# A graph network on one core: unequal-ended edges packed left, the edge sort in 448 tiles, reordered work in layer 1, whole loop bodies in layer 3

## The chip, the core and the metric

The kernel runs on one core of one Trainium2 chip. The core has five engines that run side by side and meet at semaphores: TensorE (PE, with its weight loads as PEld), VectorE (DVE), ScalarE (ACT), GpSimd (POOL) and SyncE (SP, which here only issues transfers). Sixteen DMA engines move data between the chip's memory (DRAM) and the on-chip memory. The metric is the device time of one execution in microseconds (us); lower is better. Steady measurements agree within a fraction of a per cent.

## What is computed

Fifty thousand nodes carry 128 features each. A list of 100000 directed edges holds 50000 drawn ones (25000 pairs in both directions) and one loop on each node; it is sorted by its destination. Four graph layers run one after the other, each followed by a residual sum and a layer norm:

```
x = layernorm(x + relu(segment_sum(x[src], dst) @ W0 * out_degree**-0.5 + b0))
x = layernorm(x + L1(x))   # edge scores by a sigmoid of x[src], x[dst]; sums in both directions, divided by degree; a gate mixes them
x = layernorm(x + L2(x))   # two GraphSAGE convolutions: mean of the neighbours @ A + x @ B
x = layernorm(x + L3(x))   # graph attention with 4 heads: softmax over a node's incoming edges, weighted sum, relu, product
```

Edges whose two ends are equal (all the loops, and the few drawn ones) need no gather: a node's own row is weighted with how many such edges it has (`n_self`). The other 49998 edges have to be brought to the place of their destination, and for layer 1 also to that of their source.

## The kernel before

**Places.** Nodes are cut into 112 groups of 448, each group into 4 windows of 112. Each order (by destination, k = 0, and by source, k = 1) has a table in DRAM with 128 slots for each of the 448 windows, and behind it room for late edges, those that find their window's 128 slots taken. A value in `n_late` tells each later stage whether more than two tiles of 128 late edges are in use; then it runs over all of them.

**Load** (`load_edges`). The edges arrive as 128 partitions of 782 in list order, padded to 784 columns with -1. VectorE works out window and place of each edge in a chain in which each instruction waits for the one before (lines 219 to 232), while SyncE fills both tables in DRAM with filler rows (lines 170 and 171). Line 248 is VectorE's last work here. Then all engines meet at a barrier, which waits for SyncE's transfers too.

**Sort** (`sort_edges`). One step for each of the 784 columns ("tiles" of 128 edges). VectorE makes for both orders a one-hot row of 448 windows per edge (line 335), and one of places for the equal-ended edges (line 337). TensorE adds in PSUM how many edges of a window came before each edge (line 406: three products per order, with masks that ScalarE makes for each tile at lines 311 to 313, in two banks an order), and the count of equal-ended edges (line 416). VectorE reads an edge's own rank out of this (line 346) and works out addresses for 8 tiles at a time (line 385). ScalarE copies what is to be written (line 317), and GpSimd issues for each tile one scattered write into each of the two tables (line 440). A ring of 16 tiles holds addresses and contents; a slot is free once its writes have landed.

**Later stages.** `load_tables` reads the tables back (line 487). Then come, each with an `overflow` pass for late edges, layer 0, layer 1, the two halves of layer 2, layer 3, and `finish`. In each layer every engine runs one program over the 112 groups. Such a program is a list of (lag, function): in step s the functions run in list order, each on group s minus its lag. `steps` unrolls 4 groups (16 tiles in the sort) into a loop body. `octets` unrolls 8, or with `halves=True`, as VectorE has it in layer 3, 4 inside a second loop of two rounds.

**Layer 1's gate.** TensorE makes the gate's product for a group (`gate_product`, lines 1339 and 1340, lag 6, last in its list); ScalarE takes the relu (`relu_gate`, line 1272, lag 6, last but one); in the next step TensorE makes 4 small products (`gate_dots`, line 1346, lag 7), ScalarE the sigmoid (`sigmoid_gate`, line 1278, lag 7, ninth in its list), and VectorE mixes both directions with it (`mix`, line 1218, lag 7, last in its list). All of it goes through one PSUM bank, so `gate_product` of the next group waits for `sigmoid_gate` (line 1339's wait).

## Time and profile before

| | us |
|---|---|
| median of 3 runs | 7729.07 (7725.92 to 7730.43) |
| the profiled execution | 7733.29 |
| its span | 7731.6 |

Busy shares of the span: PE 79%, DVE 73%, ACT 49%, POOL 65%. From the starts of each stage's lines the span divides into load (to 67), sort (67 to 2113), tables (to 2350), layer 0 (about 2360 to 3160), layer 1 (3219 to 4776), layer 2 (4803 to 6270), layer 3 (6280 to 7665) and finish. The shares are averages over stages with different limits, so what an edit is worth has to be read in its own stage: from the waits, and from how often the slowest line repeats.

### The profile page before, as it was taken

The numbers are of one execution on the slowest core, as the hardware profiler recorded it, in microseconds if no ns is written. First come the engines' busy times: TensorE is split into PE (matmuls) and PEld (weight loads), VectorE is DVE, ScalarE is ACT, GpSimd is POOL, SyncE is SP. The second block draws the span as 40 slices with busy tenths as digits, with TensorE's granted clock in tenths as the row PEclk, the third lists the DMA queues.
The fourth block names the chain that finished last, engine by engine and source line by source line (L and its number), as shares of the span: only waits on it lengthen the run. The fifth ranks groups of instructions, "written<-read, shape, count | busy, mean of one in ns | idle before, by whom it ended". The sixth has DMA issues, their size and how long they took to land. (4 is left out here: it accounts for less than half of the span.)

```text
span 7731.6 us, 161873 instructions
## 1 busy us (share of the span) xinstructions
PE 6100.4 (79%) x36928; PEld 4311.6 (56%) x36929; DVE 5658.4 (73%) x21265; ACT 3813.5 (49%) x11776; POOL 4993.9 (65%) x4761
## 2 busy tenths in 40 slices
PE   5666766667456999588888886876999989899996
PEld 2232333223244666466666664776888867676775
DVE  7887887878576999577777775443566669888885
ACT  3444444444204666466666664222566645554553
POOL 4777777777627888476666664776666645444452
PEclk9889888988758999788888887999999989999998
DMA  7000000000006988687888884886899956555553
GB/s 266 29 1 1 1 1 1 1 1 1 6 1 180 271 271 270 189 212 211 215 213 213 211 216 126 238 233 191 240 255 254 254 162 173 151 153 153 153 161 101
DMA packets 694270, 1155.06 MB, mean 149 GB/s; under 512 B 144186, under 2 KB 376986, under 8 KB 694068
## 3 DMA queue, kind: packets, MB, share of 16 engines
q1 hardware_dynamic: 535060, 883.12, 39.3%
q0 software_dynamic: 159008, 269.75, 14.6%
q8 instruction: 65, 1.06, 0.1%
q14 instruction: 137, 1.12, 0.0%
HBM read 758.93 MB, written 393.94 MB: 149 GB/s over the span
## 5 line engine op out<-in xcount | busy, mean ns | idle before, releaser
L406 PE MATMUL ps_rank<-hotw,before_r 128*128 128x448 bf16 x1568 | 630.9, 402 | 569.7 <-DVE hotw L335 567.6
L440 POOL DMA_INDIRECT edges_dst<-carry_r,idx x784 | 768.2, 980 | 324.4 <-issue 224.9
L893 POOL TENSOR_TENSOR l_rstd<-l_rstd,pow 112x4 f32<-112x4 f32 x336 | 427.8, 1273 | 810.1 <-DVE l_rstd L888 803.4
L440 POOL DMA_INDIRECT edges_src<-carry_r,idx x784 | 769.4, 981 | 238.9 <-issue 221.0
L346 DVE CUSTOM_DVE_ANT_0 junk<-hotw,ps_rank 128x448 f32<-128x448 bf16 x1568 | 900.6, 609 | 0.0
L406 PEld LDWEIGHTS ps_rank<-hotw,before_r 128*128 128x128 bf16 x1568 | 166.9, 106 | 929.7 <-DVE hotw L335 821.9
L904 ACT ACTIVATE l_new<-l_res,l_shift,l_rstd 112x128 f32<-112x128 f32 x1344 | 553.6, 493 | 217.7 <-DVE l_shift L898 216.1
L406 PE MATMUL ps_rank<-hotw,after_r 128*128 128x448 bf16 x1564 | 617.1, 395 | 27.2 <-DVE pos L346 24.0
L406 PE MATMUL ps_rank<-hotw,every_r 128*128 128x448 bf16 x1566 | 613.1, 392 | 0.0
L927 POOL DMA_INDIRECT l_rows_in<-heads_rows,l_idx_in x448 | 515.8, 1151 | 133.0 <-issue 126.8
L927 POOL DMA_INDIRECT l_rows_in<-own_rows,l_idx_in x448 | 474.3, 1059 | 170.0 <-issue 148.7
L927 POOL DMA_INDIRECT l_rows_in<-in_x,l_idx_in x448 | 494.4, 1104 | 130.2 <-issue 123.9
L335 DVE TENSOR_SCALAR hotw<-iota_win,win 128x448 bf16<-128x448 f16 x1568 | 541.4, 385 | 0.0
L311 ACT ACTIVATE before_r<-before,other_edge 128x128 bf16<-128x128 bf16 x784 | 314.5, 401 | 458.5 <-PE ps_node L416 426.5
L927 POOL DMA_INDIRECT l2a_rows_in<-x_rows,l2a_idx_in x448 | 435.0, 971 | 140.8 <-issue 128.9
L927 POOL DMA_INDIRECT l_rows_out<-other_rows,l_idx_out x448 | 437.2, 976 | 136.5 <-issue 136.5
L927 POOL DMA_INDIRECT l2b_rows_in<-h_rows,l2b_idx_in x448 | 438.0, 978 | 133.5 <-issue 129.1
L317 ACT ACTIVATE carry_r<-carry 128x4 int32 (+1 forms) x784 | 156.7, 200 | 676.4 <-DMA edges_src<-carry_r,idx 675.6
L1095 PE MATMUL l_ps_tab<-w_L_cat,l_new_t 128*112 128x512 f32 x896 | 471.8, 608 | 3.3 <-ACT l_new_t L1048 3.3
L1339 PE MATMUL l_ps_g<-l_h_t,w_L_w_g 128*128 128x448 f32 x224 | 163.6, 825 | 277.8 <-ACT l_gate L1278 277.8
L1218 DVE SCALAR_TENSOR_TENSOR l_res<-l_res,l_gate,l_rest 112x128 f32<-112x128 f32 x448 | 128.3, 347 | 253.0 <-ACT l_gate L1278 253.0
L416 PE MATMUL ps_node<-hotw,hotp 128*112 128x448 bf16 x784 | 309.9, 395 | 0.0
(426 smaller groups left out, 18681.2 us busy)
## 6 DMA issues: line engine op xcount, KB each, us to landing
state_rows<-l_state SPq DMA_DIRECT2D x112, 469.0 KB, 4.1
heads_rows<-l2b_heads SPq DMA_DIRECT2D x112, 455.0 KB
l_late<-late_dst SPq DMA_DIRECT2D x224, 224.0 KB
x_rows<-l_new SPq DMA_DIRECT2D x224, 224.0 KB, 2.4
own_rows<-l_tab SPq DMA_DIRECT2D x112, 448.0 KB
other_rows<-l_tab SPq DMA_DIRECT2D x112, 448.0 KB
l_other<-other_rows SPq DMA_DIRECT2D x112, 448.0 KB, 6.8
l_own<-own_rows SPq DMA_DIRECT2D x112, 448.0 KB, 8.6
```

Of the source, the lines that this page charges most:

```text
L311: act.activation(before[:, c % M, :], t["before"][:, :], ACT.Copy, scale=keep).then_inc(masks, 1)
L317: act.activation(carry[:, c % RING, :, :].rearrange("p k v -> p (k v)"), t["carry"][:, bass.ds(fix(i, c, RING), 1), :, :].rearrange("p o k ...
L335: dve.tensor_scalar(hotw[:, r, k, :], t["iota_win"][:, :], t["win"][:, k, bass.ds(tile, 1)], None, ALU.is_equal).then_inc(hot, 1)
L346: dve.tensor_tensor_reduce(junk[:, k, :], hotw[:, c % M, k, :], ps_rank[k][c % 2][:, 0:NW], 1.0, 0.0, ALU.mult, ALU.add, pos[:, c % RING, ...
L406: add = lambda part, at: pe.matmul(ps_rank[k][c % 2][:, 0:NW], part[:, at % M, :], hotw[:, at % M, k, :], start=False, stop=True, skip_gro ...
L416: pe.matmul(ps_node[:, 0:NW], hotp[:, r, :], hotw[:, r, 0, :], start=False, stop=False).then_inc(used, 1)
L440: pool.indirect_dma_start(dram["edges"][k], bass.IndirectOffsetOnAxis(ap=idx[:, r, k:k + 1], axis=0), carry[:, r, k, :], None, bounds_chec ...
L893: pool.tensor_tensor(self.rstd[:, b, :], self.rstd[:, b, :], self.t["pow"][0:W, 0:G], ALU.pow).then_inc(self.rstd_ready, 1)
L904: ins = act.activation(out[:, w, :], r[:, w, :], ACT.Identity, scale=self.rstd[:, b, w:w + 1], bias=self.shift[:, b, w:w + 1])
L927: pool.indirect_dma_start(self.rows[:, r, w, :], None, self.table, bass.IndirectOffsetOnAxis(ap=self.idx[:, r, w:w + 1], axis=0)).then_inc ...
L1095: pe.matmul(ps_tab[w][0:W, :], new_t[:, c % 2, w * W:(w + 1) * W], wts["L1_cat"][:, :], start=True, stop=False)
L1339: pe.matmul(ps_g[:, 0:GN], wts["L1_w_g1"][:, 0:D], h_t[0][:, c % 2, :], start=True, stop=False)
```

## The change

The load gains a compaction. Each partition's unequal-ended edges are moved to the left, in order: a scan counts how many equal-ended or padding edges lie before each, and this number of columns is hopped in ten rounds, one for each bit. Only the first 448 columns (`z.cols`) are then sorted. What lies in the other 336 goes straight into the room for late edges: filler, or, if a partition had more than 448 unequal-ended edges, the edges themselves, and then `many` makes `n_late` large. This filler is made for both orders (`rest_fill`) and written by SyncE as pairs of 4-byte numbers, 8 bytes every 16. In the inputs drawn here no partition has more than 415 unequal-ended edges.

The sort runs over 448 tiles. No masks are made any more, since an edge that does not count has no window; ranks need two products per order instead of three, in one bank an order. Equal-ended edges are counted apart, over all 784 columns, 28 for each 16 sorted tiles, by a step function of windows on ScalarE (`self_windows`) and one-hot places on VectorE (`self_places`). Addresses and contents lie in a ring of 32 tiles, freed and copied in batches of 8. ScalarE's and GpSimd's loop bodies there hold 32 tiles, VectorE's 16 inside a loop of two rounds.

Layer 1's three lists are put in another order. In layer 3 VectorE's body holds all 8 groups.

```diff
+        self.cols = self.nt // SELF * RING
@@ load_edges
-            ch(dve.tensor_tensor(t["self_edge"][:, :], val[:, 0, :], val[:, 1, :], ALU.is_equal))
-            ch(dve.tensor_scalar(t["other_edge"][:, :], t["self_edge"][:, :], -1.0, 1.0, ALU.mult, ALU.add))
+            ch(dve.tensor_tensor(same[:, :], val[:, 0, :], val[:, 1, :], ALU.is_equal))
+            ch(dve.scalar_tensor_tensor(t["self_edge"][:, :], val[:, 0, :], 0.0, same[:, :], ALU.is_ge, ALU.mult))
+            ch(dve.tensor_scalar(keep[:, :], same[:, :], -1.0, 1.0, ALU.mult, ALU.add))
+            for k in range(2):
+                ch(dve.tensor_scalar(pairs[:, :, k], val[:, k, :], 0.0, None, ALU.max))
+            ch(dve.memset(tmp[:, 0, :], 0.0))
+            ch(dve.tensor_tensor_scan(before_it[:, :], same[:, :], tmp[:, 0, :], 0.0, ALU.add, ALU.add))
+            ch(dve.tensor_tensor(hops[:, :], before_it[:, :], keep[:, :], ALU.mult))
+            ch(dve.tensor_scalar(left[:, :], before_it[:, NT - 1:NT], -1.0, float(NT), ALU.mult, ALU.add))
+            both = pairs[:, :, :].rearrange("p n k -> p (n k)").bitcast(I32)
+            for b in range(NT.bit_length()):
+                d = 1 << b
+                ch(dve.tensor_scalar(hop[:, :], hops[:, :], d, None, ALU.bitwise_and))
+                ch(dve.copy_predicated(both[:, 0:NT - d], hop[:, d:NT], both[:, d:NT]))
+                ch(dve.scalar_tensor_tensor(hopping[:, :], hop[:, :], 0.0, hops[:, :], ALU.is_gt, ALU.mult))
+                ch(dve.tensor_tensor(hops[:, :], hops[:, :], hopping[:, :], ALU.subtract))
+                ch(dve.tensor_tensor(hops[:, 0:NT - d], hops[:, 0:NT - d], hopping[:, d:NT], ALU.add))
...
+            sp.wait_ge(rest_made, 4)
+            for k in range(2):
+                sp.dma_start(dram["edges"][k][z.listed + P * C:z.entries, :].rearrange("(p c) v -> p c v", p=P), rest_fill[:, :, k, :],
+                             allow_slow_non_contiguous=True).then_inc(init_out, 16)
+            sp.wait_ge(init_out, 96)
@@ sort_edges
-    NW, NT = z.nw, z.nt
+    NW, NT = z.nw, z.cols
-            def mask(i, c):
-                wait(act, used, fix(i, c, RING) - M + 3)
-                keep = t["other_edge"][:, bass.ds(fix(i, c, RING), 1)]
-                act.activation(before[:, c % M, :], t["before"][:, :], ACT.Copy, scale=keep).then_inc(masks, 1)
-                act.activation(after[:, c % M, :], t["after"][:, :], ACT.Copy, scale=keep).then_inc(masks, 1)
-                act.activation(every[:, c % M, :], t["ones"][:, :], ACT.Copy, scale=keep).then_inc(masks, 1)
+            def self_windows(i, c):
+                for m in self_tiles(c):
+                    tile = i.count(c, RING) * SELF + m % SELF
+                    wait(act, self_used, tile - MS + 1)
+                    act.activation(to_win[:, m % MS, :], t["iota_win"][:, :], ACT.Sign, bias=t["past_win"][:, bass.ds(tile, 1)]).then_inc(self_win, 1)
+            rounds(act, [(0, self_windows), (10, carry_on)], 0, NT, QUEUE)
+            rounds(dve, [(2, read_rank), (3, find_late), (FIND, address), (0, one_hot), (0, self_places)], 0, NT, QUEUE, halves=True)
             def ranks(i, c):
-                tile, r = fix(i, c, RING), c % M
-                pe.wait_ge(masks, tile * 3 + 3)
+                tile = fix(i, c, RING)
+                for m in self_tiles(c):
+                    one = i * SELF + m
+                    pe.wait_ge(self_place, one + 1)
+                    pe.wait_ge(self_win, one + 1)
+                    pe.matmul(ps_node[:, 0:NW], at_place[:, m % MS, :], to_win[:, m % MS, :], start=False, stop=False).then_inc(self_used, 1)
-                    wait(pe, taken, (tile - 2) * 2 + k + 1)
-                    if not isinstance(tile, int) or tile >= 2:
-                        add(after, c - 2)
+                    wait(pe, taken, (tile - 1) * 2 + k + 1)
                     if not isinstance(tile, int) or tile >= 1:
-                        add(every, c - 1)
+                        add(t["after"], c - 1)
                     pe.wait_ge(hot, tile * 2 + k + 1)
-                    add(before, c).then_inc(rank, 1)
+                    add(t["before"], c).then_inc(rank, 1)
             def send(i, c):
+                r, b = c % QUEUE, i.count(c, BATCH)
+                if c % BATCH == 0:
+                    if not isinstance(b, int) or b >= 2:
+                        pool.wait_ge(sent[r // BATCH - 2], (i.count(c - 2 * BATCH, QUEUE) + 1) * SENT)
+                        pool.sem_inc(freed, 1)
+                    wait_then_step(pool, place, b + 1, step)
+                    wait_then_step(pool, carried, b + 1, step)
@@ layer1
-            steps(dve, [(4, weigh), (8, lambda i, c: norm.shifts(dve, i, c)), (3, lambda i, c: edge_dots(i, c, 0)),
-                        (3, lambda i, c: edge_dots(i, c, 1)), (1, place), (5, difference), (3, own_part), (7, mix)], 0, z.ng, NRING)
+            steps(dve, [(4, weigh), (7, mix), (3, lambda i, c: edge_dots(i, c, 0)), (3, lambda i, c: edge_dots(i, c, 1)),
+                        (8, lambda i, c: norm.shifts(dve, i, c)), (3, own_part), (5, difference), (1, place)], 0, z.ng, NRING)
-            steps(act, [(3, own_scores), (5, lambda i, c: copy_h(i, c, 0)), (5, lambda i, c: copy_h(i, c, 1)), (4, lambda i, c: means(i, c, 0)),
-                        (3, sigmoid), (4, lambda i, c: means(i, c, 1)), (2, copy_turned), (8, normalize), (7, sigmoid_gate), (6, relu_gate),
-                        (0, list_edges)], 0, z.ng, NRING)
+            steps(act, [(5, lambda i, c: copy_h(i, c, 0)), (7, sigmoid_gate), (3, own_scores), (5, lambda i, c: copy_h(i, c, 1)),
+                        (4, lambda i, c: means(i, c, 0)), (3, sigmoid), (4, lambda i, c: means(i, c, 1)), (2, copy_turned), (8, normalize),
+                        (6, relu_gate), (0, list_edges)], 0, z.ng, NRING)
-            steps(pe, [(3, lambda i, c: spread_windows(i, c, 0)), (3, lambda i, c: spread_windows(i, c, 1)), (5, lambda i, c: turn_h(i, c, 0)),
-                       (4, lambda i, c: add_up(i, c, 0)), (5, lambda i, c: turn_h(i, c, 1)), (4, lambda i, c: add_up(i, c, 1)), (7, gate_dots),
-                       (2, turn), (6, gate_product)], 0, z.ng, NRING)
+            steps(pe, [(5, lambda i, c: turn_h(i, c, 0)), (3, lambda i, c: spread_windows(i, c, 0)), (7, gate_dots),
+                       (3, lambda i, c: spread_windows(i, c, 1)), (4, lambda i, c: add_up(i, c, 0)), (5, lambda i, c: turn_h(i, c, 1)),
+                       (4, lambda i, c: add_up(i, c, 1)), (2, turn), (6, gate_product)], 0, z.ng, NRING)
@@ layer3
-            octets(dve, [(5, edge_logits), (3, split_terms), (6, weigh), (4, lambda i, c: largest(i, c, (0, 1))), (7, lambda i, c: divide(i, c, 0)),
+            rounds(dve, [(5, edge_logits), (3, split_terms), (6, weigh), (4, lambda i, c: largest(i, c, (0, 1))), (7, lambda i, c: divide(i, c, 0)),
                         (11, lambda i, c: norm.shifts(dve, i, c)), (6, own_loops), (4, lambda i, c: largest(i, c, (2, 3))), (4, tops),
-                        (7, lambda i, c: divide(i, c, 1)), (9, residual), (2, place)], 0, z.ng, halves=True)
+                        (7, lambda i, c: divide(i, c, 1)), (9, residual), (2, place)], 0, z.ng, LONG)
```

## Rows read from the trace of the kernel before

**Rows 1.** The page: the span.

```profile
span 7731.6 us, 161873 instructions
```

**Rows 2.** The page's costliest groups: the sort's scattered writes, and idle time before them.

```profile
L440 POOL DMA_INDIRECT edges_dst<-carry_r,idx x784 | 768.2, 980 | 324.4 <-issue 224.9
...
L440 POOL DMA_INDIRECT edges_src<-carry_r,idx x784 | 769.4, 981 | 238.9 <-issue 221.0
```

**Rows 3.** Timeline (start, duration, us): first and last scattered write, then the next stage.

```profile
91.71 1.14 POOL L440 DMA_INDIRECT edges_dst<-carry_r,idx  x1 [85.78 <-ACT carry_r L317]
...
2105.93 0.98 POOL L440 DMA_INDIRECT edges_src<-carry_r,idx  x1 [0.30 <-issue]
...
2113.81 0.36 SPq L487 DMA_DIRECT2D tb_tab<-edges_dst  x1
```

**Rows 4.** Waits in the sort, 300 to 1900 us: total us, times, longest.

```profile
DVE idx L385 <- DMA edges_src<-carry_r,idx: 302.4, 77, 4.1
```

**Rows 5.** Timeline of VectorE in the sort, one tile.

```profile
1601.87 0.58 DVE L335 TENSOR_SCALAR hotw<-iota_win,win 128x448 bf16<-128x448 f16 x2
1602.37 0.30 DVE L337 TENSOR_SCALAR hotp<-iota_w,place,self_edge 128x112 bf16<-128x112 f16 x1
1602.59 0.61 DVE L346 CUSTOM_DVE_ANT_0 junk<-hotw,ps_rank 128x448 f32<-128x448 bf16 x1
...
1603.67 0.83 DVE L335 TENSOR_SCALAR hotw<-iota_win,win 128x448 bf16<-128x448 f16 x2
```

**Rows 6.** Timeline of VectorE in the load.

```profile
37.75 0.98 DVE L220 TENSOR_TENSOR self_edge<-edge_ends 128x784 f32<-128x784 f32 x1
38.76 0.57 DVE L221 TENSOR_SCALAR other_edge<-self_edge 128x784 f32<-128x784 f32 x1
...
46.98 1.79 DVE L227 SCALAR_TENSOR_TENSOR edge_ends<-edge_quo,edge_ends 128x1568 f32<-128x1568 f32 x1
...
58.53 0.42 DVE L236 TENSOR_TENSOR att_tmp<-w_L_W,w_L_att_src 128x256 f32<-128x256 f32 x1
...
64.95 1.12 DVE L248 COPY bias<-bias_part 1x768 bf16<-1x768 bf16 x3
```

**Rows 7.** DMA view, 2117.45 to 2118.15 us: reads of 8-byte pieces.

```profile
DMA packets 493, 0.03 MB, mean 36 GB/s; under 512 B 487, under 2 KB 487, under 8 KB 493
```

**Rows 8.** Timeline of SyncE's queue: two issues, of 256 and 128 pieces.

```profile
28.40 3.48 SPq L166 DMA_DIRECT2D w_L_w_g<-in_L_gnn_w_g  x1
...
33.32 0.43 SPq L166 DMA_DIRECT2D w_L_b_e<-in_L_gnn_b_e  x1
```

**Rows 9.** Layer 1, 3400 to 4600 us: busy us by engine, granted clock, DMA share, GB/s.

```profile
3400.00:4600.00 1200.00, 977.04 (x5675) 740.38 (x5676) 929.74 (x3556) 813.65 (x2568) 825.30 (x800) 0.88 0.81 213
```

**Rows 10.** Waits in layer 1, 3400 to 4600 us.

```profile
ACT l_gate_hid L1272 <- PE l_ps_g L1340: 270.9, 89, 3.5
...
DVE l_res L1218 <- ACT l_gate L1278: 199.2, 89, 2.5
...
POOL l_rstd L893 <- DVE l_rstd L888: 132.5, 86, 2.0
```

**Rows 11.** Timeline of layer 1: ScalarE's gate and scores, TensorE's gate product.

```profile
3805.68 0.28 ACT L1278 ACTIVATE l_gate<-l_ps_g,w_L_b_g 112x4 f32<-112x4 f32 x1
3809.47 0.64 ACT L1272 ACTIVATE l_gate_hid<-l_ps_g,w_L_b_g_col 128x448 f32<-128x448 f32 x1 [3.51 <-PE l_ps_g L1340]
...
3815.25 0.32 ACT L1250 ACTIVATE l_score<-l_dot,w_L_b_e 128x8 f32<-128x8 f32 x1
...
3806.10 1.83 PE L1339 MATMUL l_ps_g<-l_h_t,w_L_w_g 128*128 128x448 f32 x2 [2.53 <-ACT l_gate L1278]
```

**Rows 12.** Waits in layer 3, 6650 to 7450 us.

```profile
DVE l_logit L1674 <- issue: 65.9, 15, 9.3
```

**Rows 13.** DMA queues (packets, MB, share): layer 3, 6587 to 6688 us.

```profile
q14 instruction: 5, 0.04, 0.1%
```

**Rows 14.** DMA queues, the sort, 300 to 1900 us: the only one listed.

```profile
q0 software_dynamic: 39840, 1.04, 1.9%
```

More of the change, by code:

```diff
@@ L86, in steps, with __init__, count, place @@
                 f(full, s - lag - full * ring)
+class Round:
+    def __init__(self, i, size, half=None):
+        self.i, self.size, self.half = i, size, half
+    def count(self, c, ring):
+        return self.i * (self.size // ring) + (0 if self.half is None else self.half * (self.size // 2 // ring)) + c // ring
+    def place(self, c):
+        x, step = c % self.size, self.size // 2
+        if self.half is None:
+            return x
+        if isinstance(self.half, int):
+            return (x + self.half * step) % self.size
+        return self.half * step + x if x < step else self.half * -step + x
+def rounds(eng, stages, lo, hi, size, halves=False):
+    longest = max(lag for lag, _ in stages)
+    head = -(-(longest + size) // size) * size
+    body = size // 2 if halves else size
+    def run(i, u):
+        for lag, f in stages:
+            f(i, u - lag)
+    for s in range(lo, min(lo + head, hi)):
+        for lag, f in stages:
+            if s - lag >= lo:
+                f(Round(s // size, size, s % size // body if halves else None), s % body - lag)
+    first = (lo + head) // size
+    full = max(first, (hi - 1) // size)
+    if full > first:
+        with eng.Fori(first, full) as i:
+            if halves:
+                with eng.Fori(0, 2) as half:
+                    for u in range(body):
+                        run(Round(i, size, half), u)
+            else:
+                for u in range(body):
+                    run(Round(i, size), u)
+    for s in range(min(full * size, hi), hi + longest):
+        for lag, f in stages:
+            if lo <= s - lag < hi:
+                f(Round(full, size), s - lag - full * size)
+def self_tiles(u):
+    return range(u * SELF // RING, (u + 1) * SELF // RING)
+def slots(place, n):
+    return slice(place, place + n) if isinstance(place, int) else bass.ds(place, n)
 def fix(i, c, ring):
@@ L146, in load_edges @@
     quo = sb("edge_quo", [P, 2, NT], FP32)
-    fill = sb("fill", [P, max(z.nw, NT), 2], I32)
-    zeros = sb("zero_rows", [P, 16 * D], FP32)
+    C = z.cols
+    fill = sb("fill", [P, max(z.nw, C), 2], I32)
+    rest_fill = sb("rest_fill", [P, NT - C, 2, 2], I32)
+    column = sb("column", [P, NT], FP32)
+    filler = sb("filler", [P, 1], FP32)
+    same = sb("same", [P, NT], FP32)
+    keep = sb("keep", [P, NT], FP32)
+    before_it = sb("before_it", [P, NT], FP32)
+    left = sb("left", [P, 1], FP32)
+    hops, hop, hopping = (sb(n, [P, NT], I16) for n in ("hops", "hop", "hopping"))
+    pairs = sb("pairs", [P, NT, 2], U16)
     r1 = sb("bias_r1", [96, NB * D], FP32)
@@ L331, in one_hot @@
             def one_hot(i, c):
-                r, tile = c % M, fix(i, c, RING)
-                wait(dve, used, tile - M + 3)
+                r, tile = c % M, i.count(c, 1)
+                wait(dve, rank, (tile - M + 3) * 2)
                 for k in range(2):
@@ L351, in find_late @@
                     return
-                b, half = i * 2 + c // 8, (c % RING) // 8
-                first = fix(i, c, RING) - 7
+                b, half = i.count(c, 8), (c % RING) // 8
+                first = i.count(c, 1) - 7
                 ranks = pos[:, half * 8:half * 8 + 8, :]
-                dve.wait_ge(taken, fix(i, c, RING) * 2 + 2)
+                dve.wait_ge(taken, i.count(c, 1) * 2 + 2)
                 wait(dve, place, b - 1)
```

219 lines of the change are left out of this document (101 added, 118 removed).

## The prediction

> **What bounds the kernel now.** The stages follow one another behind barriers, so I read each by itself: the page for the costliest lines, the waits of a stretch inside the stage, then the timeline of one period. The profiled execution took 7733.3 us, with a span of 7731.6 [rows 1]; the sum below is made against 7733.3, which is 4.2 above the median of the three runs.
>
> The sort is a quarter of the span, and there GpSimd is the bound. The page shows 1568 scattered writes of 0.98 us, with some 0.3 us of "issue" ahead of most [rows 2]. The timeline confirms it: the first starts at 91.71 and the last at 2105.93, so 1567 intervals took 2014.2 us, 1.285 us each and 2.57 us a tile, and the next stage starts 7.9 us later [rows 3]. VectorE waits for these writes to free its ring: 302 of 1600 us, over 1600 / 2.57 = 623 tiles 0.49 us each, so its own work is 2.57 - 0.49 = 2.08 us a tile [rows 4].
>
> Layer 1 is bound by no engine but by a loop through several. GpSimd issued or computed 9 instructions a step, so 800 of them are 88.9 steps in 1200 us, 13.5 us a step [rows 9]. TensorE, ScalarE and VectorE all stand idle in the same chain: ScalarE 3.0 us a step for the gate's product, VectorE 2.2 for the gate, TensorE 2.5 [rows 10, 11]. Layer 3 is bound by VectorE, of which more below.
>
> **The sort loses 336 tiles.** 672 writes fewer at 1.285 us are 863.8 us, if GpSimd stays the bound [rows 3]. Removing masks and two of six rank products gives nothing beyond that, as neither engine set the pace. Does VectorE stay below 2.57? It keeps its two one-hots and two rank reads per tile and makes 1.75 place rows instead of one. Such a row holds it for 0.22 us (1602.37 to 1602.59) [rows 5], so the tile costs 2.08 + 0.75 x 0.22 = 2.25 us. Its ring grows from 16 to 32 tiles, so short stalls are absorbed. One bank an order adds a wait: TensorE may touch it only after the rank was read. Between two reads of one order VectorE has the other read, two one-hots and the place rows, 2.25 - 0.54 = 1.7 us; the products of that order need two of some 0.4 us and a weight load. Covered, also if each took twice that. What queues behind this wait is the other order's pair, which has the same slack. ScalarE has 1.75 step rows per 2.57 us in place of three masks; at 0.64 us for an activation of 448 columns (line 1272) [rows 11] they take 1.1 us. GpSimd's new waits are three per 8 tiles, for writes issued two batches (some 20 us) before. The first batch needs 13 tiles on VectorE at 0.17 us more each: +2 us. **Sort: -862.**
>
> **The load gains a chain.** Every instruction waits for the last, so pitches count: a two-input one on 784 columns 1.01 us (37.75 to 38.76), a one-input one 0.60 (38.76 plus 0.57 and a semaphore), a two-input one on 1568 columns 1.82 [rows 6]. The ten hop rounds are 10 x (0.60 + 4 x 1.01) = 46.4 us. The 16-bit types and the predicated copy are not in the trace: if the one-input rate held for four of the five the rounds take 34, if the copy and the scan ran at the 1568 rate 55. Around them, up to `rest_made`: two comparisons, `keep`, two packings, a memset, the scan (1.8) and `hops`, 7.7 us; window and place of the destination, 8 x 0.60 + 3 x 1.01 + 0.6 = 8.4; unpacking, `keep` and eight instructions on 336 columns, 6.2. Sum 68.7, so the filler is ready at 37.75 + 69 = 107 us. VectorE goes on with the 448 columns (some 13 us) and what stood at 58.53 to 66.07 (7.5 us) [rows 6] and is done at 127.
>
> The filler is the step least certain. Two transfers with 128 x 336 pieces of 8 bytes each, 86016 in all; SyncE waits for them, and the barrier for SyncE, so all beyond 127 us lies bare. The nearest row is the read of late edges in 8-byte pieces: 493 packets in 0.70 us, 1.42 ns a piece [rows 7], which gives 122 us. They would land at about 107 + 122 + 2 = 231. The sort started at 67 (66.07 plus the barrier), so **load: +164**. Ends: two issues of SyncE took 3.48 us for 256 pieces (13.6 ns, with a wait in it) and 0.43 us for 128 (3.4 ns) [rows 8]; at the latter the filler takes 293 us, at the former 1170. Below, it can be covered as far as 20 us by VectorE's rest: +60. I take the 1.42 because it is the only row with pieces of that size through that path.
>
> The Trainium skill speaks against this part (DMA: Bandwidth & Descriptors, Rules for kernel authors): a strided last dimension becomes one descriptor per element; its table of measured sizes adds about 10.5 ns per packet. By that figure, an estimate from the page, the 86016 pieces would take 903 us and eat the sort's gain; the row just used, 1.42 ns a piece through all sixteen engines, does not agree with it for 8-byte reads.
>
> **Layer 1's order.** Today's loop is: gate sigmoid (3805.68), gate product (3806.10), relu (3809.47) [rows 11], then all of ScalarE's list until the next sigmoid, 13.5 us later. With `sigmoid_gate` second and `gate_product` last, the product no longer waits for it. What is late next? First GpSimd: 13.5 less its wait for `rstd`, 132.5 / 89 = 1.5 [rows 10], is 12.0. Second, a new loop: `mix` now stands ahead of `edge_dots` on VectorE, so the scores wait for the gate. Relu to sigmoid about 1.3 us (`gate_dots` between), mix with its statistics 2.8, edge dots 3.2, ScalarE from score to relu 4.0 plus 0.6, semaphores 0.2: 12.1. VectorE alone needs 13.5 - 2.2 = 11.3, TensorE 11.0 and the DMA engines 0.81 x 13.5 = 10.9 [rows 9, 10]. With several loops this near each other I add 0.3: 12.4 us, 1.1 less over 112 steps. **Layer 1: -123.** Bounds: nothing (0) if the new loop costs what the old did; 168 at 12.0.
>
> **Layer 3's bodies.** VectorE stood 65.9 us in 800 at the first line of its body, up to 9.3 at a time, waiting for nothing that the profile shows [rows 12]; with 8 rounds in that stretch that is some 8.2 us per 8 groups, at the outer loop's end. In the 101 us of one such round the instruction queue fetched 5 blocks of 8 KB [rows 13], and over 1600 us of the sort, with 39 loop ends, none [rows 14]. So a jump back to code that is no longer held costs a fetch. One body of 8 groups is twice as long: the inner jump goes, but the outer one finds its target gone as well. If it is one block instead of two in a row I count 1.5 us for each of 10 rounds: **-15**. Ends: +15 if the longer body fetches more, -82 if all stalls vanish.
>
> The skill has this as a rule (Runtime: NRT & Kernel Launch, Instruction fetch mechanics): a taken branch whose target is outside a window of two pages stalls for its fetch. By it the body of 8 groups would stall at each end too, so the sum stays; the trace agrees that the stall sits at the jump.
>
> **Sum.** -862 + 164 - 123 - 15 = -836. 7733.3 - 836 = 6897, and with the profiled run's 4 above the median **6893 us**.
>
> **Rivals.**
> - *VectorE becomes the sort's bound.* Its nested loop of 16 tiles meets the jump stall of layer 3: 16 x 2.25 + 8.2 = 44.2 us against GpSimd's 41.1. For it: the body has more instructions than before. Against: before, the loop of 16 tiles fetched nothing [rows 14]. 28 bodies x 3.1 = +87: 6980. Chance 0.12.
> - *The filler's pieces cost 3.4 ns* [rows 8]: +171, 7064. Chance 0.09.
> - *Layer 1 stays at 13.5* since `mix` blocks `edge_dots` behind it: +123, 7016. Chance 0.11.
> - *Layer 3's stalls vanish and layer 1 reaches 12.0*: -67 - 45, 6781. Chance 0.09.
> - *Slower than before.* The same filler, if each 8-byte write to DRAM costs what the slow issue shows, 13.6 ns [rows 8]: 1170 - 122 = +1048, 7941. It decides from (122 + 836) / 86016 = 11.1 ns a piece. Chance 0.02.
> - *The change doesn't do what it says*: a partition over 448 unequal edges would set `n_late` high and send every overflow pass through its whole loop. The drawn edges have at most 415, so I give it 0.005.
>
> **Chances and range.** The forecast and what lies within 50 us of it: 0.565. The range 6790 to 7070 takes in VectorE's bound, the 3.4 ns filler and a layer 1 without gain, and at the lower end most of the case in which layer 3's stalls go; a wider filler lies outside. 0.2% of 7729 is 15 us, about what a measurement of this kernel can tell from no change. Faster 0.97, within 0.01, slower 0.02.
>
> **What would show each step.** Right: 896 scattered writes 1.285 us apart and a short wait of VectorE for the ring; the first scattered write near 258 us, with the late tables' filler in some 86000 small packets that end near 230; in layer 1 steps of 12.4 us, the wait of line 1339 for the gate gone and GpSimd's wait below 0.5 us; in layer 3 one long "issue" wait per 8 groups, with five or more fetches. Wrong: writes further apart than 1.3 us with GpSimd waiting for addresses; an idle stretch of all engines far beyond 230 us; ScalarE's scores late in layer 1; no fetches in layer 3.

## The result and the profile after

The changed kernel takes 7208.02 us (median of 4 runs, 7200.82 to 7213.01), the kernel before 7727.49 in the same comparison: a ratio of 0.9327, 95% interval 0.9311 to 0.9344. The forecast was 6893 with a range up to 7070, so the gain was 520 us and not 836. The profiled execution took 7213.01, its span 7211.2. By stage, each counted from its own first instruction or transfer to that of the next stage in the two traces (layer 1 with the `overflow` pass ahead of it, layer 3 from its first gather):

| us | before | after | change | forecast |
|---|---|---|---|---|
| load | 67.2 | 451.2 | +384.0 | +164 |
| sort | 2046.6 | 1192.2 | -854.4 | -862 |
| layer 1 | 1612.3 | 1624.4 | +12.1 | -123 |
| layer 3 | 1394.1 | 1334.3 | -59.8 | -15 |
| all others | 2611.4 | 2609.1 | -2.3 | 0 |

Two terms missed to the same side, the load by 220 us and layer 1 by 135; layer 3 gave 45 back.

**Load.** The window view of the changed kernel (busy us of each engine, granted clock, DMA share, GB/s), then SyncE's queue in its timeline:

```profile
95.00:130.00 35.00, 0.00 (x0) 0.00 (x0) 19.95 (x35) 0.00 (x0) 0.00 (x0) 1.00 1.68 2
130.00:300.00 170.00, 0.00 (x0) 0.00 (x0) 0.00 (x0) 0.00 (x0) 0.00 (x0) 1.00 1.85 2
300.00:400.00 100.00, 0.00 (x0) 0.00 (x0) 0.00 (x0) 0.00 (x0) 0.00 (x0) 1.00 1.98 2
400.00:450.00 50.00, 0.00 (x0) 0.00 (x0) 0.00 (x0) 0.00 (x0) 0.00 (x0) 1.00 1.36 1
```

```profile
95.24 0.69 SPq L248 DMA_DIRECT2D edges_dst<-rest_fill  x1
95.98 170.04 SPq L248 DMA_DIRECT2D edges_src<-rest_fill  x1
```

VectorE is done at 116.5; from there to 451 no engine computes anything, while the DMA engines are full (a share over 1 means that their packets overlap) and move 2 GB/s. From the first issue at 95.24 to the sort's start at 451.1 the 86016 pieces took 356 us, 4.1 ns each, where [rows 7] had promised 1.42 and [rows 8] bounded it with 3.4 and 13.6. VectorE's chain was quicker than forecast, as these lines of its timeline show (one hop round, the first of ten):

```profile
45.79 0.37 DVE L311 TENSOR_SCALAR hop<-hops 128x784 int16<-128x784 int16 x1
46.19 1.03 DVE L312 COPY_PREDICATED pairs<-hop,pairs 128x783 int32<-128x783 int16 x1
47.26 0.98 DVE L313 SCALAR_TENSOR_TENSOR hopping<-hop,hops 128x784 int16<-128x784 int16 x1
48.27 0.57 DVE L314 TENSOR_TENSOR hops<-hops,hopping 128x784 int16<-128x784 int16 x1
48.87 0.57 DVE L315 TENSOR_TENSOR hops<-hops,hopping 128x783 int16<-128x783 int16 x1
```

The copy and `scalar_tensor_tensor` run at the rate of [rows 6], the two 16-bit sums at 0.57 us and the mask at 0.37: 3.7 us a round, 35 for ten.

**Sort.** The tile view of `edges_dst`, and VectorE's waits from 600 to 1600 us (total, times, longest):

```profile
L566 POOL DMA_INDIRECT edges_dst<-carry_r,idx x448: 979/979/1140, 478.0 to 1631.0; - x150
```

```profile
DVE junk L470 <- PE ps_rank L532: 53.2, 34, 2.0
DVE junk L470 <- issue: 46.1, 34, 3.0
DVE idx L506 <- POOLq L562: 15.1, 14, 6.9
```

This answers [rows 3, 4]. 448 pairs of writes lie in 1153 us, 2.58 us a tile or 1.29 a write: GpSimd is still the bound at its old pace. VectorE's wait for the ring shrank to 15.1 us in 1000, and waits for nothing that the profile shows, up to 3.0 us long, have come into its loop.

**Layer 1.** GpSimd's groups from 2930 to 4130 us (busy, mean ns | idle before) and the longest waits of the other engines there; of before answer [rows 9, 10]:

```profile
L1001 POOL DMA_INDIRECT l_rows_in<-own_rows,l_idx_in x351 | 563.9, 1607 | 96.8 <-issue 95.3 <-ACT l_idx_in L1362 1.5
L1001 POOL DMA_INDIRECT l_rows_out<-other_rows,l_idx_out x352 | 340.8, 968 | 107.3 <-issue 105.1 <-DVE l_rstd L962 2.1
L967 POOL TENSOR_TENSOR l_rstd<-l_rstd,pow 112x4 f32<-112x4 f32 x87 | 90.8, 1044 | 2.0
```

```profile
DVE l_shift L972 <- POOL l_rstd L967: 213.0, 87, 3.8
...
PE l_ps_z L1387 <- DMA l_rows_out<-other_rows,l_idx_out: 192.0, 75, 4.7
...
ACT l_gate L1352 <- PE l_ps_g L1420: 102.0, 88, 3.5
```

Before, from 3400 to 4600 us, TensorE waited for the gate:

```profile
PE l_ps_g L1339 <- ACT l_gate L1278: 225.3, 89, 2.5
```

This wait is gone, as forecast, and so is GpSimd's wait for `rstd`. But GpSimd is now full, with 790 instructions or 87.8 steps in 1200 us, 13.7 us a step, and the others wait for it. Its first four gathers of a step have grown to 1607 ns. The timeline of one step shows where (`own_part` makes `l_full`, `difference` makes `l_res` and then `l_rest`, called rest below, `place` the one-hot rows `l_hot`, and `weigh` makes `l_hot_w` of them):

```profile
3407.14 1.29 DVE L1254 TENSOR_TENSOR l_full<-l_full,l_late 112x512 f32<-112x512 f32 x2
3407.22 1.52 POOL L1001 DMA_INDIRECT l_rows_in<-own_rows,l_idx_in  x1 [0.18 <-issue]
...
3408.96 0.68 DVE L1285 SCALAR_TENSOR_TENSOR l_rest<-l_x,l_h 112x512 f32<-112x512 f32 x1
3409.03 3.58 POOL L1001 DMA_INDIRECT l_rows_in<-own_rows,l_idx_in  x1 [0.30 <-issue]
...
3409.56 1.15 DVE L932 TENSOR_TENSOR l_hot<-slot_place,iota_w 128x448 f32<-128x448 f16 x2
...
3410.63 1.16 DVE L1275 TENSOR_TENSOR l_hot_w<-l_hot,l_score 128x448 f32<-128x448 f32 x2
```

A gather of otherwise 0.95 us starts with `rest` and ends at 3412.61, 0.82 us after `weigh`'s second product (L1275, to 3411.79). `place` (L932), last in the new list, lies with `weigh`, first in the next step's, and `rest` ahead of both in one unbroken run. The gather had already stood past the ends of `rest`, of both products of `place` and of the first of `weigh`.

**Layer 3.** VectorE's wait ahead of its first line, 6030 to 6830 us, and the instruction queue in the same stretch; of before answer [rows 12, 13]:

```profile
DVE l_logit L1748 <- issue: 33.5, 8, 5.1
```

```profile
q14 instruction: 44, 0.36, 0.1%
```

One stall of 4.2 us for each 8 groups, with fetches of 8 KB (0.36 MB in 44), where [rows 12] had some 8.2.

### The profile page after: what moved, and what is told of

Same layout as the page of the kernel before. It is cut to its first block and busy times, and to the rows that moved or that the text cites. A ratio compares the mean times of both kernels' runs of the same rounds, so it can differ in the third digit from the quotient of the medians.

```text
span 7211.2 us, 141850 instructions
## 1 busy us (share of the span) xinstructions
PE 5523.3 (77%) x33853; PEld 4061.4 (56%) x33853; DVE 5043.8 (70%) x18899; ACT 3415.1 (47%) x9480; POOL 4584.8 (64%) x4091
## 3 DMA queue, kind: packets, MB, share of 16 engines
q8 instruction: 64, 1.05, 0.1%
## 5 line engine op out<-in xcount | busy, mean ns | idle before, releaser
L566 POOL DMA_INDIRECT edges_dst<-carry_r,idx x448 | 441.2, 985 | 608.0 <-issue 606.5
L1001 POOL DMA_INDIRECT l_rows_in<-own_rows,l_idx_in x448 | 713.7, 1593 | 128.6 <-issue 122.4
L430 ACT ACTIVATE to_win<-iota_win,past_win 128x448 bf16<-128x448 f16 x784 | 460.1, 656 | 597.5 <-PEq L171 400.3
L470 DVE CUSTOM_DVE_ANT_0 junk<-hotw,ps_rank 128x448 f32<-128x448 bf16 x896 | 519.8, 613 | 100.0 <-PE ps_rank L532 53.4
L566 POOL DMA_INDIRECT edges_src<-carry_r,idx x448 | 441.3, 985 | 136.5 <-issue 136.5
L532 PE MATMUL ps_rank<-hotw,after 128*128 128x448 bf16 x894 | 362.3, 405 | 114.6 <-DVE pos L470 81.7
L530 PE MATMUL ps_node<-to_win,at_place 128*112 128x448 bf16 x784 | 280.5, 423 | 177.8 <-DVE at_place L461 135.9
L1387 PE MATMUL l_ps_z<-l_other,l_hot_t 112*128 112x128 f32 x896 | 154.0, 326 | 263.4 <-DMA l_rows_out<-other_rows,l_idx_out 262.1
L532 PE MATMUL ps_rank<-hotw,before 128*128 128x448 bf16 x896 | 354.0, 395 | 0.0
L955 DVE BATCH_NORM_STATS2 l_stats<-l_res 112x6 f32<-112x128 f32 x1344 | 293.1, 281 | 15.7
```

The costliest lines, as they stand in the source:

```text
L430: act.activation(to_win[:, m % MS, :], t["iota_win"][:, :], ACT.Sign, bias=t["past_win"][:, bass.ds(tile, 1)]).then_inc(self_win, 1)
L470: dve.tensor_tensor_reduce(junk[:, k, :], hotw[:, c % M, k, :], ps_rank[k][:, 0:NW], 1.0, 0.0, ALU.mult, ALU.add, pos[:, c % RING, k:k + 1 ...
L530: pe.matmul(ps_node[:, 0:NW], at_place[:, m % MS, :], to_win[:, m % MS, :], start=False, stop=False).then_inc(self_used, 1)
L532: add = lambda part, at: pe.matmul(ps_rank[k][:, 0:NW], part[:, :], hotw[:, at % M, k, :], start=False, stop=True, skip_group_check=True)
L566: pool.indirect_dma_start(dram["edges"][k], bass.IndirectOffsetOnAxis(ap=idx[:, r, k:k + 1], axis=0), carry[:, r, k, :], None, bounds_chec ...
L955: ins = dve.bn_stats(self.stats[:, c % 2, w, :], r[:, w, :])
```

## Experiments

Differences are read by stage, since barriers part the stages. The variants ran later and on four chips, each beside the kernel before (7724 to 7731 there); the chip of the changed kernel isn't on record. With the 8-byte filler unchanged (e2 to e4), their sort starts at 423 to 424 us and not at 451: about 28 us of each difference to 7208 are that. A difference between chips is the likely reason, but no run shows it.

**e1_contig: the filler in one piece per partition.**

```diff
-    rest_fill = sb("rest_fill", [P, NT - C, 2, 2], I32)
+    rest_fill = sb("rest_fill", [P, 2, NT - C, 2], I32)
-                ... rest_fill[:, :, k, :], allow_slow_non_contiguous=True)
+                ... rest_fill[:, k, :, :])
```

The two instructions that fill `rest_fill` are indexed accordingly.

> The changed kernel with the late tables' filler laid out one order after the other on chip, so that each partition's 336 rows are one piece of 2688 bytes and 256 pieces replace 86016 of 8 bytes; the numbers written are the same. In the changed kernel the first piece was issued at 95.2 us and the sort started at 451.1, while VectorE's chain ended near 116.5. Theory (the pieces cost some 4.1 ns each and nothing else fills the gap): the sort starts near 120 us, 330 us earlier, and the kernel takes about 6878 us (6860 to 6900). Rival (the wait comes from the place in DRAM or from the other transfers of the load, not from the number of pieces): the sort starts later than 300 us and the kernel stays above 7050.

6876.71 us (ratio 0.8897, 0.8882 to 0.8912). The load ends at 116.9, 0.4 after VectorE's last work: the whole gap was the pieces.

**e5_piece16: half as many pieces of 16 bytes.** Every second column of `rest_fill`, both pairs at once, goes to two neighbouring rows of the table (`rest_fill[:, k::2, :, :]`). This is right only as long as all of it is filler, as it is here; it leaves out the case of a partition with more than 448 unequal-ended edges.

> The changed kernel with the strided filler cut into pieces of 16 bytes instead of 8: 43008 pieces, the same bytes. In the runs of the changed kernel's variants the sort started at 423 us, 328 after the filler's first issue. Theory (each piece costs a fixed time, some 3.8 to 4.1 ns over all engines, whatever it holds): the wait halves, the sort starts near 260, the kernel takes about 7020 (7000 to 7045). Rival (small transfers cost by their bytes, or by the place in DRAM): the sort starts at 400 or later, 7160 or more.

6974.77 us, the sort starts at 224.6: (224.6 - 95.2) / 43008 = 3.0 ns a piece against 3.8 for 8 bytes in e2 to e4, which ran on another chip. The same bytes in half as many pieces took 129 us and not 328, so the number of pieces counts far more than the bytes; and the price of a piece isn't fixed either, as one of half the size cost more. Both theories missed the time, the first by 45 us.

**e6_twoqueues: the second order from ScalarE's queue.**

```diff
+            act.wait_ge(rest_made, 4)
+            act.dma_start(dram["edges"][1][...], rest_fill[:, :, 1, :], allow_slow_non_contiguous=True)
```

SyncE issues only the first order's.

> The changed kernel with the second order's filler issued by ScalarE's queue instead of SyncE's, so that two queues work through the 8-byte pieces at once. Theory (the sixteen DMA engines themselves are busy with the pieces, their busy share is 1.7 to 2.0 in that stretch): the sort starts at 423 to 451 as before, within 20 us of the changed kernel, 7170 to 7215. Rival (one queue's descriptors are made too slowly, SyncE sat 170 us in its second issue): the sort starts near 260, about 7030.

7153.93 us, the sort starts at 392.5, 31 us earlier than with one queue. The DMA view from 90 to 430 us shows both queues with the same number of packets:

```profile
q1 hardware_dynamic: 46816, 14.17, 88.8%
q10 hardware_dynamic: 43024, 0.34, 80.1%
```

A second queue takes off a tenth, somewhat more than the theory allowed. The engines, not the queue, set the rest.

**e10_read: the same pieces as reads** (added to e9_l1_two_lists, below).

```diff
+                sp.dma_start(read_back[:, :, k, :], dram["edges"][k][...], allow_slow_non_contiguous=True)
```

> The kernel of e9_l1_two_lists with one thing added to the load: once the (contiguous) filler has landed, the same 2 x 43008 rows of 8 bytes are read back from DRAM into a tile on chip with the 16-byte stride that the changed kernel's filler had. It gives the price of 8-byte reads through all engines over a long stretch, where the forecast had taken 1.42 ns a piece from a burst of 493 such reads. Theory (an 8-byte piece costs some 3.8 ns in either direction once the burst is long, so the short row misled): the load grows from 117 to about 445 us, the kernel from 6650 to 6980 (6950 to 7010). Rival (reads cost 1.42 ns as the row showed, and only writes are dear): the load grows by 122 us, 6772 (6760 to 6800).

6671.9 us, below both forecasts. SyncE issues the reads at 97.75 and 98.48, and the sort starts at 151.3: at most 53.5 us for 86016 reads, 0.62 ns each. The DMA view from 110 to 118 us agrees, with 13601 packets in 8 us, 0.59 ns:

```profile
DMA packets 13601, 0.11 MB, mean 14 GB/s; under 512 B 13601, under 2 KB 13601, under 8 KB 13601
```

So the direction decides. A long burst of 8-byte reads is even cheaper than [rows 7], an 8-byte write six times as dear.

**e3_l1_old: layer 1's three lists in the old order.**

> The changed kernel with layer 1's three lists put back into the old order; everything else stays. This is the price of the reordering by itself. From the stage bounds of the two traces layer 1 takes 1624 us in the changed kernel and 1612 in the old one. Theory (the reordering costs as much as these bounds say): about 12 us faster, 7196 (7188 to 7204). Rival (layer 1 was slowed by something the rest of the change brought, and the new order gains as forecast): 7240 or more.

7159.52 us. Layer 1 takes 1607.9, 16.5 less than in the changed kernel; most of the other 32 us is the filler's 28, which the expectation had not allowed for. The reordering as a whole costs what the stage bounds said.

**e2_l1_place: one entry of VectorE's new list moved.**

```diff
-            steps(dve, [(4, weigh), (7, mix), (3, ... 0), (3, ... 1),
-                        (8, ... norm.shifts ...), (3, own_part), (5, difference), (1, place)], 0, z.ng, NRING)
+            steps(dve, [(4, weigh), (7, mix), (3, ... 0), (3, ... 1), (1, place),
+                        (8, ... norm.shifts ...), (3, own_part), (5, difference)], 0, z.ng, NRING)
```

> The changed kernel with one entry of VectorE's list in layer 1 moved: the one-hot rows (place) stand behind the second edge dots, where the old order had them, instead of last, so that they no longer lie directly between difference and weigh. Theory (GpSimd is layer 1's bound now, and its gathers are held up while VectorE runs rest, the one-hot rows and the weighting back to back, 3.6 us for a gather that overlaps all three): the mean of the gathers of own_rows falls from 1.59 to about 1.1 us, a step takes 12.0 to 12.8 us instead of 13.6, the kernel is 90 to 180 us faster (7030 to 7120). Rival (the gathers are long because the DMA engines are full, or the new loop through mix and the scores sets the step): the gathers stay at 1.5 us or the step stays at 13.5 or more, 7190 to 7230.

7001.38 us. Layer 1 takes 1450.5 us, 174 less than in the changed kernel and 162 less than before. GpSimd makes 880 instructions in 1200 us, 12.3 us a step, where 12.4 had been forecast, and the gathers of `own_rows` are short again, while those of `other_rows` have grown from 968 to 1125 ns. The kernel's time lies below the expected range by about the 28 us of the filler. GpSimd's groups from 2900 to 4100 us:

```profile
L1001 POOL DMA_INDIRECT l_rows_out<-other_rows,l_idx_out x390 | 438.6, 1125 | 118.9 <-issue 118.9
L1001 POOL DMA_INDIRECT l_rows_in<-own_rows,l_idx_in x388 | 394.6, 1017 | 107.0 <-issue 103.4 <-DVE l_rstd L962 3.7
```

**e4_l3_halves: layer 3's body halved again** (`halves=True`, as in the kernel before).

> The changed kernel with VectorE's body in layer 3 halved again (4 groups inside a second loop of two rounds), everything else kept. Theory (the 60 us that layer 3 gained come from the loop alone: about 5 us less stall at each of some 11 jumps): 55 to 65 us slower, 7265 to 7275, and the issue waits ahead of the first line of the body are 8 us per 8 groups again. Rival (the gain comes from where the code lies in memory or from the clock): within 20 us of the changed kernel.

7158.79 us: not slower but faster. Layer 3 takes 1309.0 us against 1334.3 with the whole body and 1394.1 before, although the body of 257 instructions is that of before. VectorE's wait from 6000 to 6800 us, and the instruction queue:

```profile
DVE l_logit L1748 <- issue: 3.6, 9, 0.4
```

```profile
q14 instruction: 6, 0.05, 0.0%
```

Stalls and fetches are both gone. Against the changed kernel's 7208 layer 3 gives 25 us and the filler, as in e2 and e3, 27; the other stages differ by a few. The loop has the instructions of before, so what is left of the rival is that it lies at another place in the code; the next run tests that in the kernel before.

**x1_before_shift8: the kernel before with eight instructions more.**

```diff
+            for j in range(8):
+                dve.memset(shift[:, j:j + 1], 0.0)
```

> The kernel before with nothing but eight one-element memsets on VectorE at the start of layer 3, which move the code behind them by eight instructions. With VectorE's halved body layer 3 took 1394 us in the kernel before and 1309 in the changed kernel with the body halved again: the same 257 instructions in both, but stalled at the jump in the one and not in the other. Counted in the program, the outer loop (262 instructions) starts at instruction 4443 before and 5113 there; taken in blocks of 8 KB or 128 instructions that is place 91 and place 121. Theory (the stall appears only where the loop reaches into a fourth block, which with a start-up part of some 34 instructions ahead of the counted ones is so at place 91 but not at 99): the issue waits of 8 to 9 us vanish, layer 3 takes about 1309 us, the kernel 85 us less than before, 7644 (7635 to 7655). Rival (the stalls come from something else that the changed kernel brought): 7729, no change.

7644.9 us, ratio 0.9888 (0.9871 to 0.9904); layer 3 takes 1309.6. Eight memsets that do nothing gain 85 us. VectorE's wait from 6500 to 7300 us, and the instruction queue, where [rows 12, 13] had 65.9 us and 5 fetches in each round:

```profile
DVE l_logit L1677 <- issue: 3.6, 9, 0.4
```

```profile
q14 instruction: 4, 0.03, 0.0%
```

**e7_best: the three edits together** (e1, e2 and e4).

> Three edits of the runs before together: the filler laid out contiguously, the one-hot rows of layer 1 behind the second edge dots, and VectorE's body in layer 3 halved. The stages are separated by barriers, so their times should add: load 117, sort 1193, tables 230, layer 0 826, layer 1 1451, layer 2 604 + 887, layer 3 1309, finish 63, sum 6680 and with the 2 us around the span 6682 (6660 to 6700). Rival (one edit moves the code of a later stage and brings layer 3's stalls back): 6760 or more.

6671.34 us. The stages add up as expected (load 116.7, sort 1192.0, layer 1 1443.4, layer 3 1310.4).

**x2_best_shift: e7_best with VectorE's code moved by 60 instructions in the sort and 38 more in layer 3.**

> The combined kernel (e7_best) with VectorE's code moved twice: 60 one-element memsets at the start of the sort and 38 at the start of layer 3. Layer 3's loop then starts at counted instruction 5211, place 91 of a block of 128, as in the kernel before; the sort's loop of 319 instructions goes from place 59, where it stood in four blocks and stalled up to 3 us at a jump, to 119, where it stands in three. Theory (a loop stalls exactly where it reaches into a fourth block, and the sort's stalls are absorbed because GpSimd is its bound): layer 3 goes from 1310 to 1394 us; the sort shows no issue waits of VectorE above 0.5 us any more and takes 1192 us as before, plus 4 us of memsets; the kernel 6671 + 84 + 6 = 6761 (6750 to 6772). Rivals: layer 3 stays at 1310 (the place in the block isn't the cause), 6677; or the sort becomes 20 us or more faster, VectorE having been its bound.

6755.9 us, layer 3 back at 1393.6, the sort at 1193.6. VectorE's waits from 5400 to 6200 us in layer 3:

```profile
DVE l_logit L1753 <- issue: 48.3, 14, 7.8
```

In the sort the "issue" waits ahead of the rank reads, 44.1 us from 300 to 1200 us with e7_best, are gone, and its time didn't fall: the ring had absorbed them.

**e9_l1_two_lists: e7_best with VectorE's list of layer 1 in the old order**, ScalarE's and TensorE's in the new one.

> The combined kernel (e7_best) with VectorE's list of layer 1 in the old order (mix last, one-hot rows after the dots) and the lists of ScalarE and TensorE in the new one. It prices the part of the reordering that takes the gate's product out of the loop. Theory (the wait of the product for the gate's sigmoid set the old step of 13.5 us, and GpSimd's 12 us set the next bound): gathers of 1.0 us and a layer 1 of 1440 to 1500 us. Rival (mix has to come early on VectorE too, or rstd reaches GpSimd late and holds its gathers): 1540 us or more, with a wait of GpSimd for rstd of over 1 us a step.

6649.77 us, layer 1 in 1417.6, less than expected and 26 us less than with VectorE's list of e2 (1443.4 in e7_best). The two lists that take the gate's product out of the loop bring the whole gain; VectorE's new list takes from it.

**e8_l1_weigh: `weigh` between the two dots, `place` last.**

> The combined kernel (e7_best) with VectorE's list of layer 1 as mix, first dots, weigh, second dots, shifts, own part, difference, place. The one-hot rows are last again, as in the changed kernel, but weigh no longer follows them: what follows is mix, which waits for the gate. Theory (a gather on GpSimd stands still while VectorE runs rest, the one-hot rows and weigh without a gap, and with one of them elsewhere most of that is gone): the mean of the gathers of own_rows stays below 1.25 us (1.59 in the changed kernel, 0.96 in e2_l1_place), layer 1 takes 1440 to 1540 us. Rival (the gathers are long because the one-hot rows come late in the step, which delays the turned rows and bunches the transfers): the mean stays at 1.5 us or more and layer 1 at 1600 or more.

7218.47 us. The gathers are short (999 and 1129 ns), so `place` standing late doesn't by itself make them long; in a step of 17 us, though, the engines meet in other phases than before. Layer 1 takes 1991.3 us, which neither theory had: `weigh` behind the dots that wait for the gate holds up the sums, and these the next gate. The waits from 2700 to 3800 us:

```profile
ACT l_h_t L1339 <- PE l_ps_h L1405: 465.0, 65, 7.3
DVE l_res L1291 <- ACT l_gate L1351: 404.1, 64, 6.5
PEld l_ps_sum L1394 <- issue: 302.5, 65, 5.0
POOL l_rows_in L1000 <- ACT l_idx_in L1361: 296.2, 64, 5.0
```

**e12_own_between: as in the changed kernel, but difference, own part, place** (e7_best otherwise).

> The combined kernel e7_best with the one-hot rows last again as in the changed kernel, but difference and own part exchanged: shifts, difference, own part, place, then weigh. In the changed kernel rest (0.68 us) lay directly ahead of the one-hot rows; here own part (two additions, 1.3 us) does, and rest ahead of that. Theory (any unbroken run of such instructions holds a gather, and it is the one-hot rows and weigh that matter most): the mean of the gathers of own_rows is 1.5 to 1.7 as in the changed kernel, layer 1 takes 1600 to 1660 us. Rival (only the sequence rest, one-hot rows, weigh holds it, the additions of own part let it through in between): the mean is 1.2 to 1.4, layer 1 1500 to 1560.

6875.53 us, layer 1 in 1645.8, gathers of 1670 ns (2560 to 3660 us), all as the theory has it. In its timeline the run after `rstd` is unbroken for 4.6 us, and again the second gather ends 0.83 us after it:

```profile
3005.29 0.69 DVE L1281 TENSOR_TENSOR l_res<-l_h 112x512 f32<-112x512 f32 x1
3005.36 1.51 POOL L1000 DMA_INDIRECT l_rows_in<-own_rows,l_idx_in  x1 [0.19 <-issue]
...
3007.18 3.57 POOL L1000 DMA_INDIRECT l_rows_in<-own_rows,l_idx_in  x1 [0.30 <-issue]
...
3008.77 1.15 DVE L1274 TENSOR_TENSOR l_hot_w<-l_hot,l_score 128x448 f32<-128x448 f32 x2
```

**e11_place_weigh: VectorE's old order with `place` last, behind mix.**

> The kernel of e9_l1_two_lists with the one-hot rows moved to the end of VectorE's old order in layer 1 (weigh, shifts, dots, difference, own part, mix, place), so that the one-hot rows and weigh of the next step follow each other without a gap (1.15 + 1.16 us), with mix and its statistics ahead of them. Theory (a gather stands still as long as VectorE works without a gap on rows it reads twice from the chip's memory, here the one-hot rows and weigh): single gathers of about 2.3 + 0.9 = 3.2 us appear, the mean of one of the two gather groups rises to 1.3 us or more (1.04 and 1.01 in e9), GpSimd's step grows by about 1.5 us and layer 1 to 1540 to 1600 us. Rival (it takes rest directly ahead of them as well): gathers stay at 1.05 to 1.15, layer 1 at 1420 to 1460.

6639.98 us (ratio 0.8591, 0.8577 to 0.8605), layer 1 in 1410.6: the lowest time of all, though its interval overlaps that of e9_l1_two_lists (0.8590 to 0.8619). `place` and `weigh` lie side by side here too, but the gathers keep 1069 and 970 ns:

```profile
3003.31 1.16 DVE L931 TENSOR_TENSOR l_hot<-slot_place,iota_w 128x448 f32<-128x448 f16 x2
...
3004.32 0.98 POOL L1000 DMA_INDIRECT l_rows_out<-other_rows,l_idx_out  x1 [0.30 <-issue]
3004.39 1.15 DVE L1274 TENSOR_TENSOR l_hot_w<-l_hot,l_score 128x448 f32<-128x448 f32 x2
```

My theory, that these two suffice, fell. The pair stands ahead of `rstd` here; in the changed kernel and in e12 `shifts` waits for `rstd`, so GpSimd's first gathers and VectorE's run of 4 to 6 us start together in every step. This gather ends 0.83 us after the end of `place`'s second product (3004.47), so it got in between `place` and `weigh`, where those of the changed kernel and of e12 did not. Why it could and they could not stays open.

## Why the prediction was wrong, step by step

- **The sort.** Right: 896 writes at 1.29 us, -854 against -862. Of its rival, VectorE as the bound, the mechanism came and the price didn't: stalls up to 3.0 us at the jump, inside the 32 tiles of the ring. x2 took them away and the sort stayed as it was.
- **VectorE's chain in the load.** Right in its form, 12 us too dear: the filler was ready at 95 and not at 107. The rounds took 35 us, the lower of the two ends (34).
- **The filler: the failed step.** "The nearest row is the read of late edges in 8-byte pieces ... I take the 1.42 because it is the only row with pieces of that size through that path." It was a read and the step adds a write. The writes took 4.1 ns a piece here, not 1.42: 356 us in place of 122. The row had the right size and the wrong direction; of the ends, 3.4 ns came nearest. The Trainium skill (DMA: Bandwidth & Descriptors, Specifications) says that below 512 bytes the DMA engine does a read-modify-write; the cheap reads of e10 and the dear writes agree with it in sign, though no run shows that mechanism. The page's 10.5 ns per packet, weighed in the prediction, isn't met either: 0.6 ns read, 3.0 to 4.1 ns written.
- **Layer 1's order: the second step that failed.** The loop was read rightly: without the product's wait the step falls to 12.3 us (e2) or less (e9, e11). What failed was the next bound. The prediction took GpSimd's 12.0 us from a trace in which its gathers took 1.05 us and held them fixed while it moved VectorE's `place` and `difference` next to `weigh`. They grew to 1.61 us. Against e2 the four inward gathers cost 4 x 0.59 us more and the four outward ones 4 x 0.16 less, 1.7 us of GpSimd's time; the step is 1.4 us longer (13.7 to 12.3). Of the new loop through `mix` nothing was seen as a bound; the rival "layer 1 stays" gave the right size by another cause.
- **Layer 3's body.** The stall for each 8 groups and its fetches came, at 4.2 us and not some 6.7. Missed was that the old stall was an accident of place: at another place the old body has none, and beats the new one by 25 us. The prediction's "before, the loop of 16 tiles fetched nothing" was the clue, since that loop had 289 instructions and more than layer 3's 257. The shorter stall is 10 rounds x 4.0 = 40 of the 60 us gained. The other 20 may be the work that the second loop needs for itself (518 VectorE instructions for 8 groups counted in the trace before, 463 after); no run parts it off.
- **The range.** The filler's rival (+171) and layer 1's (+123) were priced one at a time, and what they describe came together: 6893 + 171 + 123 = 7187. An upper end that lets two independent ones meet would have come within 21 us of the time; beyond it, pieces of 4.1 ns and not 3.4 cost 63 us more, and layer 3 gave 45 back.

## What to carry to other kernels

Price a small transfer from a row of its own direction, and if there is none, lay the data out so that there are no small pieces: here that cost a few lines and gave 307 us (the sort's start against e2 to e4) to 334 (against the changed kernel). When a list is reordered, ask of each engine's neighbours in time what they do to GpSimd's gathers, not only who waits for whom. Before a loop is unrolled or halved, look whether its stall comes from where its code lies; some dummy instructions ahead of it tell.

## What the runs showed of the hardware

- Pieces of 8 bytes cost 3.8 to 4.1 ns written to DRAM and 0.6 ns read from it, pieces of 16 bytes 3.0 ns written, over all sixteen engines. Two queues instead of one took off a tenth.
- Instruction fetches of VectorE's loop come in 8 KB (0.36 MB in 44), which is taken as 128 instructions here. Counting the program's instructions and setting some 32 to 36 ahead of them for a start-up part (a number fitted to these cases alone), the seven placings seen follow one rule: a loop that touches three such blocks runs without fetches, one that touches four stalls at its jump. Layer 3's 262 instructions stalled at place 91 (before, x2) and not at 99 (x1) or 121 (e4, e7); the sort's 319 stalled at 59 and not at 119 (x2), the old sort's 289 at 112 didn't; the whole body of 463, which can't lie in three, stalled wherever it was run. The Trainium skill (Runtime: NRT & Kernel Launch, Instruction fetch mechanics) has the stall of a taken branch whose target has left the window; its pages are of 16 KB, 256 instructions. The fetches here are of 8 KB, not 16; that they hold 128 instructions is an estimate from that page's figure, and the seven placings agree with it.
- A gather issued by GpSimd can stand still behind VectorE. Worked out from the starts and durations in the trace, 108 of the 216 gathers of `own_rows` over 1.3 us in the changed kernel's layer 1 end 0.82 to 0.84 us after the end of `weigh`'s last product, whatever their length, up to 3.6 us. This isn't special to `weigh`: in the kernel before all 65 gathers over 1.3 us, and in e11 all 93, end 0.81 to 0.85 us after the end of some VectorE instruction (`l_res` or `rest` for most), where one moment in ten would by chance. What sets the changed kernel and e12 apart are gathers that stood past the ends of four instructions (56 and 73 of them); e2, e8, e9 and e11 have none. The Trainium skill (SBUF — State Buffer, SBUF: two separate sides) describes a port pair that VectorE and GpSimd share and lock for whole instructions; the fixed distance to VectorE's ends agrees with it, but a lock for one instruction at a time would have let the gathers in that stood past four ends, and e11 shows that an overlap alone isn't enough.
